# Last stage of a four-layer kernel: order of the routing, spread of the scores, and buffers of the output loop

**Trace summary.** One profiled execution on the slowest core, in us unless ns is written; L12 is line 12 of the kernel. 1 busy time (PEld: TensorE's weight loads), 2 busy tenths in 40 slices (PEclk: granted clock), 3 DMA queues, 4 the chain that ended last, 5 costly groups with the idle time before them and its releaser, 6 DMA issues. The chain is left out here.

```text
span 2218.4 us, 32712 instructions
## 1 busy us (share of the span) xinstructions
PE 2034.4 (92%) x11696; PEld 1162.3 (52%) x11696; DVE 1691.9 (76%) x4498; ACT 730.6 (33%) x1472; POOL 684.3 (31%) x630
## 2 busy tenths in 40 slices
PE   6999999999999999999999999989888999996187
PEld 3555555555555555555555555545444555553023
DVE  7887797887978878978878878779477564566774
ACT  5222203224224233242242242233253332444670
POOL 4200203224224333342242242212343220234590
PEclk8999999999999999999999999999999999998588
DMA  6554434234224333352252332155243333332002
GB/s 269 190 196 157 151 91 151 74 70 133 72 65 132 77 89 105 78 147 69 64 143 72 69 101 74 51 205 203 89 145 106 118 117 152 114 114 77 0 2 118
DMA packets 143562, 246.94 MB, mean 111 GB/s; under 512 B 69619, under 2 KB 94451, under 8 KB 136947
## 3 DMA queue, kind: packets, MB, share of 16 engines
q1 hardware_dynamic: 138804, 236.82, 33.6%
q0 software_dynamic: 4608, 8.20, 1.5%
HBM read 208.67 MB, written 26.21 MB: 106 GB/s over the span
## 5 line engine op out<-in xcount | busy, mean ns | idle before, releaser
L1819 DVE TENSOR_SCALAR_CACHE_REDUCE over<-t,best 128x622 f16<-128x622 f32 x640 | 522.1, 854 | 0.9
L1309 PE MATMUL acc<-c,wkv 128*128 128x411 f16 x2304 | 426.8, 338 | 6.5 <-DMA c<-latent_split 3.5
L721 POOL TENSOR_TENSOR p<-p,p 128x400 f16<-128x400 f32 (+1 forms) x224 | 215.0, 960 | 679.6 <-ACT p L980 679.2
L1322 PE MATMUL acc<-wkv,c 128*128 128x384 f16 (+1 forms) x1920 | 345.4, 332 | 0.0
L978 ACT ACTIVATE p<-stp 128x400 f32<-128x400 f32 (+1 forms) x224 | 112.8, 503 | 653.8 <-PE stp L1383 651.0
L1309 PEld LDWEIGHTS acc<-c,wkv 128*128 128x128 f16 x2304 | 222.1, 98 | 184.0 <-issue 11.8
L1543 PE MATMUL acc<-y_tok,w_c 128*128 128x400 f16 x1536 | 269.3, 335 | 3.8 <-DVE w_c L1756 3.7
L1322 PEld LDWEIGHTS acc<-wkv,c 128*128 128x128 f16 (+1 forms) x1920 | 189.1, 101 | 131.2 <-issue 14.4
L1543 PEld LDWEIGHTS acc<-y_tok,w_c 128*128 128x128 f16 x1536 | 150.3, 98 | 116.9 <-DVE w_c L1756 5.0
L1914 DVE TENSOR_REDUCE head_max<-sco 100x1 f32<-100x822 f32 x128 | 129.4, 1011 | 72.1 <-PE sco L1363 71.6
L1248 PE MATMUL acc<-y,w 128*128 128x400 f16 x960 | 165.8, 336 | 7.6 <-DVE w L1756 6.8
(11 more groups left out here) (276 smaller groups left out, 2899.5 us busy)
## 6 DMA issues: line engine op xcount, KB each, us to landing
t<-ctx SPq DMA_DIRECT2D x64, 722.0 KB, 4.3
c<-ctx SPq DMA_DIRECT2D x128, 361.0 KB, 3.8
w_c<-w SPq DMA_DIRECT2D x32, 1024.0 KB, 4.8
w_a<-wo SPq DMA_DIRECT2D x32, 768.0 KB, 4.4
w<-wq SPq DMA_DIRECT2D x12, 1024.0 KB, 6.8
x<-x SPq DMA_DIRECT2D x4, 1600.0 KB, 11.7
latent_split<-y SPq DMA_DIRECT2D x2, 3200.0 KB, 15.4
out<-x SPq DMA_DIRECT2D x16, 400.0 KB, 2.4
```

The lines of the kernel that those rows point to most:

```text
L721: nc.gpsimd.tensor_tensor(p16[0:w, k % 4, 1, :], p32[0:w, k % 2, :], p16[0:w, k % 4, 0, :], ALU.subtract).then_inc(plo_done, 1)
L1309: mm = nc.tensor.matmul(acc[:, K_BANK[m] + h, 0:SH], wkv[:, l, j, m * P:(m + 1) * P], c16[:, r, j, half(h, SH)], start=(j == 0 and l == 0 ...
L1322: mm = nc.tensor.matmul(acc[0:w, V_BANK[n], 0:KD], c16[:, l, j, keys], wkv[:, r, j, KD:2 * KD], start=(j == 0 and (l, r) == (0, 0)), stop= ...
L1819: nc.vector.tensor_scalar(over[:, side, :], t32[:, 2 * (q % TR) + side, NQ:NC], lst[:, side, probe:probe + 1], None, ALU.is_gt, ALU.add, a ...
```

**Starting point.**

| | us |
|---|---|
| median of 3 runs | 2216.15 |
| lowest, highest | 2211.84, 2216.66 |
| profiled execution, its own time | 2220.29 |
| its span | 2218.4 |
| PE busy in the span | 2034.4 (92%) |
| DVE busy in the span | 1691.9 (76%) |

**Computes.**

```python
x = x + _L1_ffn_ref(_layernorm(x, axis=-1), A, B, Wr, br)

def _L1_ffn_ref(x, A, B, Wr, br):                      # H = 8 heads, r = 16
    router_logits = jnp.einsum('bsd,hd->bsh', x, Wr) + br
    scores = H * jax.nn.softmax(router_logits, axis=-1)
    low = jnp.einsum('bsd,hrd->bshr', x, A)
    out = jnp.einsum('bshr,hor,bsh->bso', low, B, scores)
    return SCALING * out                               # SCALING = 2
```

**Patch.** The routing moves ahead of the evacuation and the mean correction of the low-rank values. The scores are repeated 16 times on VectorE (`rw`, 100 x 512 in each of two copies) and are then turned and spread at once by eight products with the unit matrix, into banks 2 and 3 of `acc`; the transposes, the copy `rT`, the matrix `sel_head` and its load go. The scaling and the split go by halves of 400 tokens. The output loop is written out instead of a hardware loop, and takes three pairs of banks in turn.

```diff
+        def out_banks(m):
+            return (acc[:, 0:2, 0:NH_TOK], acc[:, 2:4, 0:NH_TOK], sco[:, :, 0:NH_TOK])[m % 3]
...
 # sync engine
-            sp.dma_start(sel_head[:, :], a["sel_head"]).then_inc(head_loaded, 16)
...
 # ScalarE
-            act.wait_ge(low_ready, 3)
-            nc.scalar.activation(lows16[:, 0, :], lows[:, :], ACT.Copy).then_inc(lowhi_ready, 1)
+            for h in range(2):
+                act.wait_ge(low_ready, 3 + h)
+                nc.scalar.activation(lows16[:, 0, half(h)], lows[:, half(h)], ACT.Copy).then_inc(lowhi_ready, 1)
...
 # TensorE
-            pe.wait_ge(route_step, 11)
-            pe.wait_ge(acc_evac, ACC5 + 3)
             for b in range(NB):
+                if b % 4 == 0:
+                    pe.wait_ge(route_step, 12 + b // 4)
                 at = (b % 4) * NQ
-                mm = nc.tensor.transpose(sco[0:EH, b // 4, at:at + NQ], rt[0:NQ, b, :], ident32[0:NQ, 0:NQ])
-            mm.then_inc(route_turned, 1)
-            pe.wait_ge(route_kept, 1)
-            pe.wait_ge(head_loaded, 16)
-            for h in range(2):
-                mm = nc.tensor.matmul(sco[:, h, 0:NH_TOK], sel_head[0:EH, :], rT[0:EH, half(h)], start=True, stop=True)
+                mm = nc.tensor.matmul(acc[:, 2 + b // 4, at:at + NQ],
+                                      rw[0:NQ, b, :, :].rearrange("p h r -> p (h r)"), ident32[0:NQ, 0:NQ],
+                                      start=True, stop=True)
             mm.then_inc(route_spread, 1)
-            pe.wait_ge(lowlo_ready, 3)
...
+            pe.wait_ge(lowlo_ready, 4)
+            for m in range(J):
+                pe.wait_ge(acc_evac, ACC5 + max(3, m + 1))
...                                   # the same six products, into out_banks(m)
...
 # VectorE: after the logits' evacuation
-            nc.vector.tensor_scalar(two(lows[:, :]), acc[:, 0:2, 0:NH_TOK], 1.0 / WS, None, ALU.mult)\
-                .then_inc(acc_evac, 1)
             turned = stp[0:NQ, 0:NB * (EH + 1)].rearrange("p (b g) -> p b g", g=EH + 1)
             last_moments(turned)
-            dve.wait_ge(mean_spread, 6)
-            dve.wait_ge(acc_evac, ACC5 + 2)
-            nc.vector.scalar_tensor_tensor(two(lows[:, :]), sco[:, :, 0:NH_TOK], mix_sum[:, 0:1], two(lows[:, :]),
-                                           ALU.mult, ALU.add).then_inc(acc_evac, 1)
...                                   # the routing's eleven steps
-            dve.wait_ge(route_turned, 1)
-            nc.vector.tensor_copy(two(rT[0:EH, :]), sco[0:EH, :, 0:NH_TOK]).then_inc(route_kept, 1)
+            for bs in (slice(0, 4), slice(4, NB)):
+                nc.vector.tensor_copy(rw[0:NQ, bs, :, :], rt[0:NQ, bs, :].unsqueeze(3).to_broadcast([NQ, 4, EH, ER]))\
+                    .then_inc(route_step, 1)
+            nc.vector.tensor_scalar(two(lows[:, :]), acc[:, 0:2, 0:NH_TOK], 1.0 / WS, None, ALU.mult)\
+                .then_inc(acc_evac, 1)
+            dve.wait_ge(mean_spread, 6)
+            dve.wait_ge(acc_evac, ACC5 + 2)
+            nc.vector.scalar_tensor_tensor(two(lows[:, :]), sco[:, :, 0:NH_TOK], mix_sum[:, 0:1], two(lows[:, :]),
+                                           ALU.mult, ALU.add).then_inc(acc_evac, 1)
+            dve.wait_ge(acc_evac, ACC5 + 3)
             dve.wait_ge(route_spread, 1)
-            nc.vector.tensor_tensor(two(lows[:, :]), two(lows[:, :]), sco[:, :, 0:NH_TOK], ALU.mult)\
-                .then_inc(low_ready, 1)
-            dve.wait_ge(lowhi_ready, 3)
-            nc.vector.tensor_tensor(lows16[:, 1, :], lows[:, :], lows16[:, 0, :], ALU.subtract)\
-                .then_inc(lowlo_ready, 1)
-            with dve.Fori(0, J // 2) as i:
-                for par in range(2):
-                    residual(ACC5 + 2, 2 * i + par, 2 * par, 1.0 / WS)
+            for h in range(2):
+                nc.vector.tensor_tensor(lows[:, half(h)], lows[:, half(h)], acc[:, 2 + h, 0:NH_TOK], ALU.mult)\
+                    .then_inc(low_ready, 1)
+            for h in range(2):
+                dve.wait_ge(lowhi_ready, 3 + h)
+                nc.vector.tensor_tensor(lows16[:, 1, half(h)], lows[:, half(h)], lows16[:, 0, half(h)], ALU.subtract)\
+                    .then_inc(lowlo_ready, 1)
+            for m in range(J):
+                dve.wait_ge(acc_done, ACC5 + 3 + m)
+                nc.vector.scalar_tensor_tensor(two(blk(x, m)), out_banks(m), 1.0 / WS, two(blk(x, m)),
+                                               ALU.mult, ALU.add).then_inc(acc_evac, 1)
```

More of the change, by code:

```diff
@@ L187, in build @@
         x_again, x_last = sem("x_again"), sem("x_last")
-        rank_loaded, head_loaded = sem("rank_loaded"), sem("head_loaded")
+        rank_loaded = sem("rank_loaded")
         zeroed = sem("zeroed")
@@ L256, in build @@
         att_kept, part_gate = sem("att_kept"), sem("part_gate")
-        head_turned, route_step, route_exp, route_turned = (
-            sem("head_turned"), sem("route_step"), sem("route_exp"), sem("route_turned"))
-        route_kept, route_spread = sem("route_kept"), sem("route_spread")
+        head_turned, route_step, route_exp, route_spread = (
+            sem("head_turned"), sem("route_step"), sem("route_exp"), sem("route_spread"))
         out_stored = sem("out_stored")
@@ L414, in build @@
         (mask, spill), at = row(region_e, ("mask", [P, J, NT], F16), ("spill", [P, NH_TOK], F32))
-        (sel_head, lows, logit, rt, re, rs, rT, lows16), _ = row(
-            region_e, ("sel_head", [P, P], F32), ("lows", [P, NT], F32),
+        (lows, logit, rt, re, rs, rw, lows16), _ = row(
+            region_e, ("lows", [P, NT], F32),
             ("logit", [P, NT], F32), ("rt", [P, NB, EH], F32), ("re", [P, NB, EH], F32), ("rs", [P, 3, NB], F32),
-            ("rT", [P, NT], F32), ("lows16", [P, 2, NT], F16))
+            ("rw", [P, NB, EH, ER], F32), ("lows16", [P, 2, NT], F16))
         FEATURE_SLOTS = (1, 2, 1, 1, 1, 1, 1, 2, 1, 1, 1, 1, 1, 1)
@@ L1646, in _ @@
             spread_tokens(0, sco, 0).then_inc(mean_spread, 1)
-            pe.wait_ge(route_step, 11)
-            pe.wait_ge(acc_evac, ACC5 + 3)
             for b in range(NB):
+                if b % 4 == 0:
+                    pe.wait_ge(route_step, 12 + b // 4)
                 at = (b % 4) * NQ
-                mm = nc.tensor.transpose(sco[0:EH, b // 4, at:at + NQ], rt[0:NQ, b, :], ident32[0:NQ, 0:NQ])
-            mm.then_inc(route_turned, 1)
-            pe.wait_ge(route_kept, 1)
-            pe.wait_ge(head_loaded, 16)
-            for h in range(2):
-                mm = nc.tensor.matmul(sco[:, h, 0:NH_TOK], sel_head[0:EH, :], rT[0:EH, half(h)], start=True, stop=True)
+                mm = nc.tensor.matmul(acc[:, 2 + b // 4, at:at + NQ],
+                                      rw[0:NQ, b, :, :].rearrange("p h r -> p (h r)"), ident32[0:NQ, 0:NQ],
+                                      start=True, stop=True)
             mm.then_inc(route_spread, 1)
-            pe.wait_ge(lowlo_ready, 3)
             mixb = w16[3][:, 1]
-            with pe.Fori(0, J // 2) as i:
-                for par in range(2):
[L1662 to L1670, removed]
+            pe.wait_ge(lowlo_ready, 4)
+            for m in range(J):
+                pe.wait_ge(acc_evac, ACC5 + max(3, m + 1))
+                for l in range(2):
+                    for r in range(2 - l):
+                        for h in range(2):
+                            mm = nc.tensor.matmul(out_banks(m)[:, h, :], mixb[:, l, m, :], lows16[:, r, half(h)],
+                                                  start=(l == 0 and r == 0), stop=(l == 1))
+                mm.then_inc(acc_done, 1)
         @block.vector
@@ L2427, in _ @@
             route(nc.vector.tensor_tensor(rt[0:NQ, :, :], re[0:NQ, :, :], over_heads(rs[0:NQ, 2, :]), ALU.mult))
-            dve.wait_ge(route_turned, 1)
-            nc.vector.tensor_copy(two(rT[0:EH, :]), sco[0:EH, :, 0:NH_TOK]).then_inc(route_kept, 1)
-            dve.wait_ge(route_spread, 1)
-            nc.vector.tensor_tensor(two(lows[:, :]), two(lows[:, :]), sco[:, :, 0:NH_TOK], ALU.mult)\
-                .then_inc(low_ready, 1)
-            dve.wait_ge(lowhi_ready, 3)
-            nc.vector.tensor_tensor(lows16[:, 1, :], lows[:, :], lows16[:, 0, :], ALU.subtract)\
-                .then_inc(lowlo_ready, 1)
-            with dve.Fori(0, J // 2) as i:
-                for par in range(2):
-                    residual(ACC5 + 2, 2 * i + par, 2 * par, 1.0 / WS)
+            for bs in (slice(0, 4), slice(4, NB)):
[8 more added lines that the diff above has]
+            dve.wait_ge(acc_evac, ACC5 + 3)
+            dve.wait_ge(route_spread, 1)
+            for h in range(2):
+                nc.vector.tensor_tensor(lows[:, half(h)], lows[:, half(h)], acc[:, 2 + h, 0:NH_TOK], ALU.mult)\
+                    .then_inc(low_ready, 1)
+            for h in range(2):
+                dve.wait_ge(lowhi_ready, 3 + h)
[5 more added lines that the diff above has]
```

(1 more changed line is left out.)

**Estimate beforehand.** Where the change acts nothing runs beside the chain, so every microsecond off it comes off the end: routing 2.2, spread 0.9, halves 0.7 and output 2.7 sum to 6.5 us, giving 2209.7 us, range 2205.5 to 2213.

**After the run.**

| | before | after |
|---|---|---|
| median of 7 runs, us | 2216.15 | 2209.33 |
| lowest, highest, us | 2211.84, 2219.45 | 2205.58, 2213.31 |
| span of the profiled execution, us | 2218.4 | 2211.4 |

What follows compares the result with a forecast made beforehand.

Steps and rivals of the forecast that it cites:

- Routing first: Ahead of the routing on VectorE: 1.15 us idle for the spread mean and 1.05 us correction leave the path, 2.2 us.
- The exponential's table: In the routing, once it starts sooner: the table should still be there in time; no size given.
- Spread: Last routing product to scaling: first copy 0.65 us and eight products 4.1 us, about 4.9 for 5.8, 0.9 us gained.
- Scaling and split by halves: From the scaling to the first output product: 3.3 us become about 2.6, 0.7 us gained.
- Output loop over three pairs of banks: Output blocks: TensorE 1.06 us, stores 1.03, against a period of 1.25; first two blocks at half clock; 2.7 us gained.
- Stores that fill the queues behind the faster loop: At the output stores: queues filled by the stores would take 1 or 2 us of the gain back.
- The way to a slower time: Written-out output loop fetching instructions behind the stores: 0.6 us stall on each of 16 blocks, 9.6 us, 2219 us; slower 0.03.
- The higher clock: In the spread or the first output blocks: a higher clock would give up to 4 us more.

**Why the prediction was right in its sum, and which of its terms were off.**

The forecast was 2209.7 us and the measured median 2209.33. The cause stands in the last stage alone: from the logits' evacuation to the end it took 43.03 us and takes 36.14, 6.89 of the 7.0 us between the two profiled spans. Nothing else held up the end, as forecast, and what left this chain came off the time. That the two times agree to 0.4 us is partly luck: the interval of the ratio puts the gain at 4.2 to 9.3 us, and errors of the terms cancel. The two largest parts are the output loop, 2.74 us, and the routing that no longer stands behind the mean correction, 2.24 us.

- **Routing first (its wait for the spread mean and the correction taken out from ahead of it), forecast 2.2 us, measured 2.24.** Right. The exponential's table was there in time, as forecast: loaded by 2179.45, used at 2179.80. Putting the evacuation and the correction back ahead of the routing, and nothing else, made the routing part 2.94 us longer, 0.68 of it from a slower clock in the spread of the mean and 2.26 from the order. But the order is no gain by itself: changed alone in the kernel before, it brought nothing (13.98 us for routing and spread, 14.01 before), since the scores were then turned in the banks that the correction still read, and the transposes waited 2.33 us. It pays because the spread moved to other banks. The forecast counted on that without saying so.

- **Spread (a copy that repeats the scores and eight products with the unit matrix, for transposes, copy and selection product), forecast 0.9 us, measured 1.39.** This is the step that failed: the mechanism was right and the term mis-sized. With the old transposes, copy and selection product put back in the new order, the part took 5.77 us for 4.37, so the unit-matrix products gave 1.40 in this part. The first copy was taken at 0.65 us, scaled from an operation of two sources, one of them in PSUM; it took 0.44 in the chain of waits, and the two together 0.76. The products were taken at 4.1 us, twice 2.03 at half clock; they took 3.74. The clock did stand at 0.50 throughout. On the copy, the Trainium skill's page "VectorE: DVE Perf Modes", in "Mode 2×_2P", says that an operation of a single source with both sides in SBUF can use both read ports, in 32-bit too; the trace agrees: 1024 elements in 0.76 us, 0.74 ns each, against 1.24 ns each in the scaling before (800 in 0.99).

- **Scaling and split by halves, forecast 0.7 us, measured 0.99.** The halves gave 0.69: with whole operations put back the part took 2.97 us for 2.28. The other 0.30 us was not in the forecast. It is the entry into the hardware loop: with the loop restored over three pairs of banks, the first product started 0.34 us behind the split for 0.05 written out.

- **Output loop over three pairs of banks, forecast 2.7 us, measured 2.74.** The size is right by errors that cancel. The forecast took TensorE's block at 1.06 us, 12.77 us of the loop before over 12 blocks; that stretch has 69 products, 11.5 blocks and 1.11 us each, from a loop in which TensorE stopped after every second block, and 1.11 for 1.25 over 14 blocks would have given 2.0 us. (Of the 7.3 us of VectorE's idle time, 2.69 stood ahead of the first addition and not between the additions.) Without the stops the six products take 1.015 us, and VectorE's additions, 0.99 us each and 0.02 between them, just keep pace. But the clock rose 5.4 us after the first output product, and 4.2 before the change. The same loop took 18.99 us for 20.09 in the kernel with the old spread put back, where the clock rose after 3.2 us: 1.1 us for 2.2, so the later moment cost some 0.6 us (estimate, half of 1.2), and with the moment of before the gain would have been about 3.3. What gives it is the third pair: three pairs in a hardware loop ran at 1.02 us a block too. Written out with two pairs, a block took 1.14 us, for 1.25 in the hardware loop (whose body stands once in the program) with two. The two means are not additive: each shortens or hides the hand-over between TensorE and VectorE, and the third pair hides it altogether.

- **Stores that fill the queues behind the faster loop, forecast as a risk of 1 or 2 us, measured 0.47.** The last addition stood 2.92 us ahead of the end and stands 3.39. With two pairs written out, at 1.14 us a block, it was 2.90. The queues were busy 0.96 of the time at the faster pace.

- **The way to a slower time**, instructions of the written-out loop fetched behind the stores, did not come: TensorE's blocks follow each other at 1.02 us without a gap, and from 2184 us on the queues carried the stores alone. No run shows the 0.6 us assumed for such a stall. The higher clock that could have given up to 4 us more did not come either: it stood at 0.50 from the spread to 5.4 us behind the first output product.

What stays open: what in the hardware loop over two pairs makes a hand-over 0.1 us longer (the branch, the wait against a computed value, or the computed addresses) was not tried, nor was a higher clock in the spread and in the first blocks. It is also open whether the new spread makes the clock rise later: in the three profiles with the old spread it rose 3.2 to 4.2 us after the first output product, in the five with the new one 4.8 to 5.4. If it does, the spread's 1.40 us shrink to about 0.3, by which the whole stage was longer with the old spread put back (36.46 us for 36.14).

**What to carry to other kernels.**

Read a serial last stage as a chain with its hand-overs, and when an operation moves behind another, ask in which banks its result, and what it reads, still lie: the move was worth 2.24 us with free banks and 0.03 without. A product and an evacuation that take about the same time want three pairs of buffers; with two, every hand-over is on the path, and the loop's form then matters as well. Where the stage is 2% of the run, and the run scatters by more than the change brings, compare the stage part by part in the traces, and keep the clock's moment out of the comparison.

**What the runs showed of the hardware.**

The clock did not rise at the same moment for the same loop: in the written-out loop over three pairs of banks it rose between 3.2 and 5.4 us after the first output product, and the loop moved by 1.1 us with it. In the five profiles with the unit-matrix products ahead of the loop it rose after 4.8 to 5.4 us. The Trainium skill's page "TensorE: Matmul & The Clock Gate", in Part 1, gives ±500 ns from run to run for the moment of the rise; these five agree, within 0.7 us of each other, and the 2.2 us over all the loops written out over three pairs are more. The clock fell while TensorE was still at work in three of the eight profiles, of the two kernels and six variants: the eight small products that spread the mean (sixteen in the trace) took 2.71, 2.36 and 2.49 us there, and 2.03 in the others. In the last of these three, the one with the old spread put back, the granted clock was 1.00 and then 0.50 with TensorE busy for nearly all of both stretches:

```profile
2174.80:2176.20 1.40, 1.35 (x12) 1.35 (x13) 0.90 (x6) 0.95 (x2) 0.00 (x0) 1.00 0.00 0
2176.30:2177.40 1.10, 1.05 (x6) 0.80 (x4) 0.74 (x4) 0.75 (x2) 0.00 (x0) 0.50 0.00 0
```
